# An attention block in two halves: unrolled loops, another passage between the halves, and transfers in smaller pieces spread over time

### What does this kernel compute?

```python
qkv = jnp.einsum('bcxy,oc->boxy', img, w_qkv)
...
k = jax.nn.softmax(k, axis=-1)
context = jnp.einsum('ndm,nem->nde', k, v)
content_out = jnp.einsum('nde,ndm->nem', context, q)
...
Sx = jnp.einsum('ndxy,xid->nixy', q4, Px)
Yh = jnp.einsum('nixy,neiy->nexy', Sx, v4)
mean = Yh.mean(axis=(0, 2, 3), keepdims=True)
var = Yh.var(axis=(0, 2, 3), keepdims=True)
Yh = (Yh - mean) * jax.lax.rsqrt(var + BN_EPS)
Yh = Yh * bn_gamma[None, :, None, None] + bn_beta[None, :, None, None]
...
Sy = jnp.einsum('ndxy,yid->nixy', q4, Py)
rel_pos_out = jnp.einsum('nixy,nexi->nexy', Sy, Yh)
out = content_out + rel_pos_out
return jnp.einsum('bcxy,oc->boxy', out, w_out) + b_out[None, :, None, None]
```

### Which lines change?

- All loops over images are written out.
- First half: the order of kv and sx groups goes in twos, as do the context pieces; Yh has four staging buffers in place of two. The q groups of a pair go half by half (h2), except in the last pair of an image, and each half is stored by itself between Yh stores; before, q was stored whole, behind seven of the eight Yh stores.
- The passage: `x_f` and `y_f` are one buffer, and the first two y loads are issued by the first half's program. gamma, beta and bias are loaded at the start. The statistics of Yh are worked out on one column per partition and spread by a matmul at the end. The output weights are loaded after the first q loads. VectorE normalises one piece of the first pair and not two, and the first splits come at other places.
- Second half: a y load is eight transfers of 256 KB in place of two of 1 MB; two go out when the buffer is free and two after each of the next three ro pairs, beside the q load. Residual loads go out in twos, and the projection groups of an image stand at four places, two in its last pair and two in the next image's first, four groups at each.

```diff
-YST = 2
+YST = 4
...
-                for i in range(SX):
-                    order += [("sx", hp, i), ("kv", hp + 1, i)]
+                for i in range(0, SX, 2):
+                    order += [("sx", hp, i), ("sx", hp, i + 1), ("kv", hp + 1, i), ("kv", hp + 1, i + 1)]
...
+        def load_y(sp, b, hp, pieces=range(8)):
+
+            y_f = x_f[:, hp % 2, :].rearrange("p (e x) -> p e x", x=H)
+            for k in pieces:
+                h, e = k % 2, slice(k // 2 * 16, k // 2 * 16 + 16)
+                sp.dma_start(y_f[h * 64:h * 64 + 64, e, :], y_dram[b * HP + hp].rearrange("g y h e x -> h (g y) e x")[h][:, e, :]
+                             ).then_inc(y_in[hp % 2], 16)
...
+            def q_item(hp, i):
+
+                return (i // 2 * 16, i % 2) if hp == HP - 1 else (i % 4 * 16, i // 4)
...
-                with eng.Fori(1, NB - 1) as b:
+                for b in range(1, NB - 1):
                     turn(b, loop_turn)
...
+                    else:
+
+                        sp.wait_ge(x_lo_done, NB * (CC * NXC))
+                        for k in range(YST):
+                            sp.wait_ge(y_st[k], 16 * (1 + 2 * YH // YST))
+                        load_y(sp, 0, 0)
+                        load_y(sp, 0, 1)
                     for hp in range(HP):
                         before = order is not first_turn or hp > 0
+                        def store_q(h2):
+                            sp.wait_ge(freed, evacuated(b, ("q", hp, Q - 1 if hp == HP - 1 else 4 * h2 + 3)))
...
+                        store_ys(0, 1)
+                        if hp < HP - 1:
+                            store_q(0)
+                        store_ys(2, 3)
                         if before:
-                            for i in range(4):
-                                store_y(b, hp - 1, i)
                             store_context(b * HP + (hp - 1))
-                            for i in range(4, YH - 1):
-                                store_y(b, hp - 1, i)
-                        sp.wait_ge(freed, evacuated(b, ("q", hp, Q - 1)))
...
-                        if before:
-                            store_y(b, hp - 1, YH - 1)
+                        store_ys(4, 5)
+                        if hp == HP - 1:
+                            store_q(0)
+                        store_q(1)
+                        store_ys(6, 7)
...
-                            if j < 8 and not (order is first_turn and h == 0):
+                            if j < 8 and j % 2 == 1 and not (order is first_turn and h == 0):
+                                context_piece(b, h - 1, j - 1)
                                 context_piece(b, h - 1, j)
...
-                    if hp == 0 and not first and i < RO // 2:
-                        order += [("pr", -1, CC * (i + RO // 2) + u) for u in range(2 * CC)]
-                    if hp == HP - 1 and not final and i >= RO // 2:
-                        order += [("pr", 0, CC * (i - RO // 2) + u) for u in range(2 * CC)]
+
+                    if hp == 0 and not first and i in (2, 6):
+                        order += [("pr", -1, (4 if i == 2 else 6) * CC + u) for u in range(2 * CC)]
+                    if hp == HP - 1 and not final and i in (2, 6):
+                        order += [("pr", 0, (0 if i == 2 else 2 * CC) + u) for u in range(2 * CC)]
...
-            with eng.Fori(1, NB - 1) as b:
+            for b in range(1, NB - 1):
                 turn(b, loop_turn2)
...
-        DVE_NORM = (2, 3)
+        DVE_NORM = (3,)
+
+        FIRST_SPLITS = {("sy", 5): (0,), ("sy", 7): (1,), ("ro", 1): (2, 3)}
...
-            y_f = sb("y_f", [P, 2, DK, H], F32, p2)
+            y_f = x_f[:, :, :].rearrange("p s (e x) -> p s e x", x=H)
...
-                load_y(0, 0)
                 for c in range(YC):
                     load_q(0, 0, c)
                 load_context(0, 0)
-                load_y(0, 1)
                 for c in range(YC):
                     load_q(0, 1, c)
                 sp.wait_ge(cb_lo_done, 1)
                 load_context(0, 1)
+                sp.dma_start(wo_f, w_out_t.rearrange("(a p) n -> p a n", p=P)).then_inc(w_in, 16)
                 sp.wait_ge(yb_lo_done, YC)
-                load_y(0, 2)
+                load_y(sp, 0, 2, range(2))
...
+                            if i % 2 == 1:
+                                sp.wait_ge(filled, at2(b, ("ro", hp, i)) + 1)
                             if i % 2 == 1 and more:
-                                c = i // 2
-                                sp.wait_ge(filled, at2(b, ("ro", hp, i)) + 1)
-                                load_q(b, hp + 2, c)
+                                load_q(b, hp + 2, i // 2)
+                                if i < 7:
+                                    load_y(sp, b, hp + 2, range(i + 1, i + 3))
                             if i == RO - 1 and (order is not final_turn2 or hp + 3 < HP):
                                 sp.wait_ge(yb_lo_done, (b * HP + (hp + 2)) * YC)
-                                load_y(b, hp + 3)
+                                load_y(sp, b, hp + 3, range(2))
...
-                            if hp == HP - 2 and i == 5:
-                                if order is first_turn2:
-                                    sp.wait_ge(stat, 11)
+                            if hp == HP - 2 and i % 2 == 1:
+                                if order is first_turn2 and i == 1:
                                     sp.wait_ge(w_split, 3)
-                                for u in range(XS):
+                                for u in range(i - 1, i + 1):
                                     load_residual(b, 0, u)
```

More of the change, by code:

```diff
@@ L128, in attention_kernel @@
         minus_half = sb("minus_half", [P, DK], F32)
-        acc = sb("acc", [P, 2], F32)
-        fold = sb("fold", [P, DK], F32)
+        def load_y(sp, b, hp, pieces=range(8)):
[4 more added lines that the diff above has]
+                             ).then_inc(y_in[hp % 2], 16)
+        acc = sb("acc", [P, 2], F32)
+        fold = sb("fold", [P, 2, DK], F32)
+        bias = sb("bias", [P, CC], F32)
+        gam = sb("gam", [P, 1], F32)
+        bet = sb("bet", [P, 1], F32)
+        x_f = sb("x_f", [P, CC, PIX], F32)
+        y_in = [sem(f"y_in{k}") for k in range(2)]
         p1 = ExitStack()
@@ L157, in attention_kernel @@
             s_hi = sem("s_hi", st)
+            s_const = sem("s_const", st)
             @block.sync
@@ L170, in _ @@
                     sp.dma_start(x_f[:, c, :], x_chunks[0, c]).then_inc(x_in, 16)
+                for g in range(2):
+                    half = slice(g * 64, g * 64 + 64)
+                    sp.dma_start(gam[half, :], gamma.rearrange("(e o) -> e o", o=1),
+                                 allow_slow_non_contiguous=True).then_inc(s_const, 16)
+                    sp.dma_start(bet[half, :], beta.rearrange("(e o) -> e o", o=1),
+                                 allow_slow_non_contiguous=True).then_inc(s_const, 16)
+                sp.dma_start(bias[:, :], b_out.rearrange("(c p) -> p c", p=P),
+                             allow_slow_non_contiguous=True).then_inc(s_const, 16)
                 sp.wait_ge(s_ld, 144)
+                sp.wait_ge(s_const, 80)
             @block.gpsimd
@@ L185, in _ @@
                 dve.wait_ge(s_ld, 144)
-                dve.tensor_tensor(fold[:, :], ident[:, 0:DK], ident[:, DK:P], ALU.add)
+                for g in range(2):
+                    dve.tensor_tensor(fold[:, g, :], ident[:, 0:DK], ident[:, DK:P], ALU.add)
                 dve.wait_ge(s_zero, 2)
@@ L352, in turn, with store_ys @@
                         load_x(b + 1)
+                    else:
[4 more added lines that the diff above has]
+                        load_y(sp, 0, 1)
                     for hp in range(HP):
                         before = order is not first_turn or hp > 0
+                        def store_q(h2):
+                            sp.wait_ge(freed, evacuated(b, ("q", hp, Q - 1 if hp == HP - 1 else 4 * h2 + 3)))
+                            for part, src in enumerate((q_hi, q_lo)):
+                                for g in range(2):
+                                    sp.dma_start(q_dram[b * HP + hp].rearrange("l d h g n -> l g h d n")[part, g, h2],
+                                                 src[g * 64:g * 64 + 64, h2, :, :, :].rearrange("p a y x -> p (a y x)")
+                                                 ).then_inc(q_st, 16)
+                        def store_ys(*which):
+                            for i in which:
+                                if before:
+                                    store_y(b, hp - 1, i)
+                        store_ys(0, 1)
+                        if hp < HP - 1:
+                            store_q(0)
+                        store_ys(2, 3)
@@ L843, in attention_kernel @@
             wo_f = x_res[:, 0:2, :].rearrange("p s (h c) -> p (s h) c", c=C)
[L844 to L848, removed]
+            st = sb("st", [P, 2, DK], F32, p2)
```

(28 more changed lines are left out.)

121 lines of the change are left out of this document (52 added, 69 removed).

### What did one profiled run look like?

The page is one execution under the profiler, slowest core; times in us unless marked ns, Lnnn a source line. Parts: engine busy times, 40 slices in busy tenths (PEclk is TensorE's granted clock), DMA queues, the critical chain, the costliest instruction groups (busy, mean ns, idle before and its releaser), DMA issues. The chain is left out here.

```text
span 3161.2 us, 138459 instructions
## 1 busy us (share of the span) xinstructions
PE 2684.2 (85%) x61042; PEld 2118.7 (67%) x61042; DVE 1882.7 (60%) x2989; ACT 1540.4 (49%) x2884; POOL 1226.2 (39%) x555
## 2 busy tenths in 40 slices
PE   2999998998989989988999935787888887878789
PEld 2787877877877777777777834565556555655565
DVE  5567676676676676676675526545454445444554
ACT  2555656555565565655656523444333344333343
POOL 2324425244252342433334236534343434443540
PEclk9999999999999999999999977899899899888899
DMA  3234324234243342332323276666666666666663
GB/s 136 60 79 123 97 66 148 63 77 143 70 105 102 88 132 70 97 110 77 90 68 99 63 160 127 160 174 164 164 160 167 163 164 166 165 160 163 154 176 113
DMA packets 415654, 384.31 MB, mean 122 GB/s; under 512 B 292688, under 2 KB 359504, under 8 KB 408912
## 3 DMA queue, kind: packets, MB, share of 16 engines
q1 hardware_dynamic: 395536, 341.11, 42.6%
q10 hardware_dynamic: 19520, 34.15, 3.0%
HBM read 206.37 MB, written 168.82 MB: 119 GB/s over the span
## 5 line engine op out<-in xcount | busy, mean ns | idle before, releaser
L741 POOL TENSOR_TENSOR k_f<-k_f,negmax 128x1024 f32<-128x1024 f32 x128 | 303.7, 2402 | 877.4 <-DVE negmax L706 877.4
L386 PE MATMUL bank<-w_hi,x_hi 128*128 128x256 f16 x2048 | 579.0, 283 | 46.5 <-POOL x_lo L725 23.4
L386 PE MATMUL bank<-w_lo,x_hi 128*128 128x256 f16 x2048 | 568.2, 277 | 1.4 <-issue 1.4
L386 PE MATMUL bank<-w_hi,x_lo 128*128 128x256 f16 x2048 | 567.6, 277 | 0.0
L1191 POOL TENSOR_TENSOR y_f<-y_f,y_mul 128x1024 f32<-128x1024 f32 x126 | 266.9, 2118 | 642.3 <-DMA y_f<-y_scratch 641.0
L518 ACT ACTIVATE k_f<-bank 128x256 f32<-128x256 f32 x512 | 202.1, 395 | 302.1 <-PE bank L386 302.0
L1159 DVE TENSOR_TENSOR o_lo<-bank,o_hi 128x512 f16<-128x512 f32 x256 | 167.7, 685 | 300.3 <-ACT o_hi L1076 300.3
L1076 ACT ACTIVATE o_hi<-bank 128x512 f16<-128x512 f32 x256 | 142.8, 594 | 406.4 <-PE bank L999 405.1
L386 PEld LDWEIGHTS bank<-w_hi,x_hi 128*128 128x128 f16 x2048 | 296.6, 145 | 58.2 <-DVE ybn L691 24.1
L651 DVE TENSOR_TENSOR v_lo<-bank,v_hi 128x256 f16<-128x256 f32 x512 | 213.6, 419 | 204.8 <-ACT v_hi L519 204.5
L968 PE MATMUL bank<-q,rc_both 128*64 128x64 f16 x4096 | 274.5, 245 | 71.1 <-DMA q<-q_scratch 68.0
(11 more groups left out here) (144 smaller groups left out, 8364.6 us busy)
## 6 DMA issues: line engine op xcount, KB each, us to landing
y_scratch<-yst SPq DMA_DIRECT2D x256, 256.0 KB, 3.2
y_f<-y_scratch SPq DMA_DIRECT2D x64, 1024.0 KB, 12.3
q<-q_scratch SPq DMA_DIRECT2D x256, 256.0 KB, 4.8
x_f<-x SPq DMA_DIRECT2D x16, 2048.0 KB, 11.8
q_scratch<-q_hi SPq DMA_DIRECT2D x64, 512.0 KB, 5.8
q_scratch<-q_lo SPq DMA_DIRECT2D x64, 512.0 KB, 7.6
x_res<-x SPq DMA_DIRECT2D x128, 256.0 KB, 6.8
out<-x_res ACTq DMA_DIRECT2D x128, 256.0 KB, 3.0
```

The costliest lines, as they stand in the source:

```text
L386: mm = pe.matmul(outs, lhs[a], rhs[m], start=first and n == 0, stop=last and n == 2, **kw)
L741: pool.tensor_tensor(kk, kk, negmax[:, :].unsqueeze(1).to_broadcast([P, 8, P]), ALU.add).then_inc(shifted, 1)
```

### How fast was the old version?

| | before |
|---|---|
| time, median of 3 runs | 3165.79 us (3148.64 to 3167.35) |
| time of the profiled execution | 3163.04 us |
| its span in the profile | 3161.2 us |
| TensorE busy | 2684.2 us (85%) |
| VectorE, ScalarE, GpSimd busy | 1882.7, 1540.4, 1226.2 us |
| mean granted TensorE clock | 0.941 |
| moved by DMA | 384.31 MB, 415654 packets |
| instruction transfers (q8) | 8.29 MB, for 138459 instructions |
| y load: issues, size, issue to landing | 64, 1024 KB, 12.3 us |
| q load: issues, size, issue to landing | 256, 256 KB, 4.8 us |

### What did the forecast say?

The prediction saw TensorE idle in the passage and second half, mostly on late instructions and q. Savings of 40 (passage), 70 (second half), 15 (first half) and 5 us (loops) gave 3166 - 130 = 3036 us, range 2955 to 3115 us.

### Faster or slower?

The edit saved 4.4% of the run time.

The kernel after takes 3024.49 us (median of 4, 3016.12 to 3027.03), beside 3166.43 us for the kernel before: a ratio of 0.956, with a 95% interval of 0.9521 to 0.9599. The profiled execution has a span of 3014.0 us, 147.2 us less than before. In the later series of runs, on two chips, the kernel before took 3149 to 3156 us, so runs of different series are compared here by their ratios to it. It was profiled in the first series alone, so up to some 15 us of a difference between its stretches and those of a later run can come from the series.

A forecast was written before the change was run, and what follows sets the result against it.

The forecast's parts named there:

- Second half: 70 us forecast: Second half: spreading y loads, residual loads and projection groups takes some 70 of 173 us of issue time and q waits.
- Passage: 40 us forecast: Passage: earlier y loads, with weights and wide statistics moved off it, remove 40 of some 60 us of TensorE standstill.
- First half: 20 us forecast: First half: four staging buffers and halved q stores take perhaps 15 us of a 60 us wait; unrolled loops about 5 us.
- Loops: 5 us forecast: Unrolled loops: worth about 5 us, as looped code is fetched again in each turn anyway.
- The other side: Second half: eight y issues per head pair delay q 2.5 us in each of 32, giving 3205 us; slower by over 1%: 0.05.

### Why was the prediction right, and where its terms were off?

The forecast was 3036 us, within 2955 to 3115 us; measured were 3024.5 us, 142 us less than before where 130 us were forecast. The time was met within 12 us; its terms were met less well.

The main cause of the outcome is the new form of the y loads in the second half. With everything else of the change in place and each y load as two transfers of 1 MB again, issued together, the kernel took 3090.9 us against 3027.3 us for a repeat of the changed kernel; by the ratios to the kernel before, 0.9797 against 0.9607, that is 60 us, about half of the gain. (The old kernel took 3149 to 3166 us, by the series of runs; its only profile is from the one where it took 3166 us.) Its second half took 1239.4 us, and that of the old kernel 1239.0 us.

**Second half: 70 us forecast, 67.9 us in the profiles.** The prediction read TensorE's idle time without a visible cause as program code that arrives late behind large data transfers. The traces bear that out: before, 58 of 78 idle stretches of over 0.8 us ended 1 to 2 us after a 16 KB code packet had landed, where chance gives 16%. The forecast took the 70 us from two waits, the issue time of the relative product's matmuls and the wait for q. Outside the passage these gave 48.6 us: 105.4 us fell to 73.9, and 41.8 us to 24.7. The rest came from terms that it didn't have: the other issue time of this half fell by 18.0 us (165.5 to 116.0 us in all, 49.5 less), the busy time for the same matmuls by 7.9 us (1020.1 to 1012.2 us, but 1019.9 us in the repeat, so that is scatter as likely as gain), waits for the low part of Sy (sy_lo) after the first ro group by 3.9 us, while those for the low part of the output (o_lo) rose by 10.8 us. That makes 67.6 of the 67.9 us; that the size came out so near 70 us is partly luck.

What was off besides is why: the prediction said that the bytes stay the same and that spreading takes the extreme off the bursts. Spread alone is the smaller part. With eight pieces of 256 KB all issued at once the kernel took 3052.1 us, a ratio of 0.968, so by the ratios the spread is worth 23 us, with intervals that just overlap, and the smaller size 37 us more. The prediction had no term for the size: a 16 KB packet of y held its DMA engine for 1.24 us, four of 4 KB for 1.04 us. The runs changed the size of the packets and the number of the transfers together, so these two are not told apart. That code packets wait behind the big ones is inferred from the total issue time, 165.5 to 172.3 us in the three profiles with transfers of 1 MB and 108.6 to 126.1 us in the eight with 256 KB; no record shows one such wait. Moving back the projections and the residual loads cost nothing that could be measured (0.96 against 0.9607).

**Passage: 40 us forecast, 34.5 us in the profiles (67.6 to 33.1 us).** The size was nearly right; the forecast gave one sum for the early y loads, the weights and the narrow statistics together. With the early y loads taken back alone, the passage was 43.8 us: they are worth 10.7 us of it. The other 24 us come with the constants, the narrow statistics, the smaller pieces of y and the new splits together; no run parted these. The traces show the old chain: constants that landed 18.3 us after their issue, and then a power on 64 columns that took GpSimd 10.56 us, 0.56 us on one column.

**First half: 20 us forecast, 44.7 us in the profiles.** This is the step that failed. It gave 15 us to four staging buffers and halved q stores, out of TensorE's 60.0 us of waiting for the low part of Sx (sx_lo), and 5 us to the loops, as if they added up. In the profiles that wait fell by 25.8 us, to 34.2 us. All of TensorE's idle time in the first half fell by 24.8 us (201.3 to 176.5 us), and the same 36,952 matmuls kept it busy for 19.9 us less (1653.3 to 1633.4 us, 1630.9 us in the repeat), for which the prediction had no term; the granted clock was no higher (0.97 in both).

The two parts don't add up either: with the loops alone back the first half ended at 1816.3 us, with the old schedule alone back at 1811.0 us, with neither at 1809.9 and 1808.4 us, and with both at 1834.8 us. Either of them gets most of what they bring, some 25 us together. With both back the busy time was 1651.5 us, nearly the old kernel's, but 1628.4 us with the new schedule and loops: the schedule's part is busy time. With the old schedule and the loops written out the idle time was 166.1 us in place of 183.3: the loops' part is mostly idle time. The other 20 us, from 1834.8 to the 1854.6 us of the old kernel, are idle time (183.3 against 201.3 us). They appear between the old kernel with its loops written out (1833.2 us) and the new one with the old schedule (1811.0 us) too, 22 us, of which 14.1 us are busy time, so it need not be one cause. Neither of these two is from the first series, and the old kernel took 3150 and 3149 us in theirs, so the series alone doesn't explain the 22 us. What these pairs have in common is what no run undid: q stores of 256 KB in place of 512 KB, the reused buffers of the column maxima, and the constants at the start. Which of them it is stays open.

**Loops: 5 us forecast.** With them written out in the old kernel alone the ratio was 0.9997 (0.9974 to 1.0021), so they are worth nothing there; put back in the new kernel they cost 8.8 us (14 us by the ratios, 0.9653 against 0.9607, whose intervals overlap). The argument that looped code is transferred anew in every turn held: 8.29 MB of TensorE's instructions with loops and 7.85 MB without, in the old kernel and in the new one.

**The other side did not come.** The fear was that eight issues for each y load in the queue of the q loads would delay q, by 2.5 us in each of 32 head pairs. The wait for q in the second half fell from 41.8 to 24.7 us. Its price of 3205 us doesn't follow from its words: with 80 us lost and the passage's 40 us given back, the forecast of 3036 us becomes 3156 us.

### What carries over to other kernels?

Where a long program of small instructions runs beside large loads, look at the idle time that has no visible releaser, and compare its ends with the landings of code packets: if they match, the size of the data's transfers and then their bunching are worth changing, even though the bytes stay the same; here that was worth some 60 us of 3027. Parts of a schedule that relieve the same wait don't add up: take a forecast for each alone and one for both. A chain of one-off statistics between two phases is best kept as narrow as it can be (here one power went from 10.56 to 0.56 us), and its constants loaded at a time when no one waits for them.

### What did the runs show of the hardware?

- A DMA packet of 16384 B from DRAM took 1.24 us in the mean in the second half of the kernel before, one of 4096 B 0.26 us in that of the kernel after: a quarter of the bytes in 21% of the time.
- TensorE's code came in packets of 16384 B that took 1.14 to 1.18 us in the mean, with data packets of 16384 B beside them and of 4096 B alike.
- GpSimd's power of 128x64 elements took 10.56 us, that of 128x1 0.56 us, while a product of 128x1024 took 1.92 us: by the element, the power is some 88 times as dear.
- The old kernel with written-out loops took as long as with loops (0.9997). Against the profile of the looped one, from another series of runs, its first half ended 21.4 us earlier and its second half took 19.7 us more. No cause was found.
